# Two-layer cross-attention and feed-forward kernel: layer-1 row maxima subtracted through a transposed copy and a four-row selector

**Profiler page.** The page is one execution under the profiler, slowest core; times in us unless marked ns, Lnnn a source line. Parts: engine busy times, 40 slices in busy tenths (PEclk is TensorE's granted clock), DMA queues, the critical chain, the costliest instruction groups (busy, mean ns, idle before and its releaser), DMA issues.

```text
span 949.3 us, 28567 instructions
## 1 busy us (share of the span) xinstructions
PE 858.2 (90%) x10216; PEld 683.9 (72%) x10246; DVE 692.0 (73%) x1957; ACT 431.5 (45%) x1010; POOL 484.3 (51%) x992
## 2 busy tenths in 40 slices
PE   2998899998679997799999999999999999999973
PEld 1666566666469886587878878787888878888752
DVE  2777787888533555468888888888878888887865
ACT  1555555555225654234454544445444454544432
POOL 5454577878532223334555546455454655645241
PEclk9999999999679999899999999999999999999995
DMA  7664400000456653021121212112121211212120
GB/s 211 223 239 185 185 13 19 13 11 15 132 165 161 164 156 95 15 55 33 35 58 33 61 36 59 37 34 62 33 60 36 55 41 34 63 33 56 27 54 10
DMA packets 57982, 71.37 MB, mean 75 GB/s; under 512 B 8050, under 2 KB 34546, under 8 KB 57842
## 3 DMA queue, kind: packets, MB, share of 16 engines
q1 hardware_dynamic: 43842, 45.48, 18.7%
q10 hardware_dynamic: 11952, 19.86, 5.6%
q0 software_dynamic: 2048, 4.20, 1.5%
HBM read 45.13 MB, written 24.38 MB: 73 GB/s over the span
## 4 chain that ended last, share of the span: by engine, by line
PE 80%; DVE 10%; issue 3%; DMA 2%; ACT 2%; POOL 1%; SPq 0%; ACTq 0%; POOLq 0%; DVEq 0%
PE psum L1569 8%; PE psum L1499 7%; PE psum L1586 7%; PE psum L1548 7%; PE psum L1490 6%; PE psum L1528 6%; PE psum L853 4%; PE psum L1574 4%; PE psum L843 3%; PE psum L1597 3%; PE psum L354 3%; PE psum L359 3%; PE psum L371 2%; PE psum L1559 2%; PE psum L378 1%
## 5 line engine op out<-in xcount | busy, mean ns | idle before, releaser
L1744 ACT ACTIVATE a_pT<-psum 128x512 f32<-128x512 f32 x128 | 69.5, 594 | 54.8 <-PE psum L1574 54.8
L459 ACT ACTIVATE l_pT<-psum 128x512 f32<-128x512 f32 x128 | 72.9, 598 | 40.4 <-PE psum L359 35.4
L1499 PEld LDWEIGHTS psum<-a_cTm,a_Wk 128*128 128x128 f32 x512 | 63.5, 196 | 30.0 <-issue 27.2
L1341 POOL TENSOR_TENSOR f_hd<-f_hmc,f_wmean 128x1 f32<-128x1 f32 x32 | 6.7, 211 | 151.6 <-DVE f_hr L2002 151.6
L573 DVE TENSOR_REDUCE l_mx<-psum 128x4 bf16<-128x512 f32 x128 | 81.9, 681 | 1.2 <-PE psum L345 1.0
L1889 DVE TENSOR_REDUCE a_mxf<-psum 128x4 f32<-128x512 f32 x128 | 81.1, 674 | 1.4 <-PE psum L1559 1.4
L1569 PE MATMUL psum<-a_qT,a_kT 64*128 64x128 f32 x1024 | 75.3, 287 | 5.1 <-ACT a_v L1766 1.1
L1499 PE MATMUL psum<-a_cTm,a_Wk 128*128 128x128 f32 x512 | 74.7, 291 | 3.4 <-POOL a_cTm L1298 2.7
L1490 PEld LDWEIGHTS psum<-a_xT,a_Wq 128*128 128x128 f32 x512 | 64.5, 192 | 15.2 <-issue 14.3
L1569 PEld LDWEIGHTS psum<-a_qT,a_kT 64*128 64x128 f32 x1024 | 63.0, 190 | 14.6 <-issue 14.2
L1877 DVE TENSOR_TENSOR a_kT<-psum,a_nkm 128x512 f32<-128x512 f32 x64 | 42.5, 664 | 40.7 <-PE psum L1499 40.7
(11 more groups left out here) (298 smaller groups left out, 2211.3 us busy)
## 6 DMA issues: line engine op xcount, KB each, us to landing
sorted_x<-r_zeros ACTq DMA_DIRECT2D x12, 1408.0 KB, 5.9
a_r_all<-a_r_rows SPq DMA_DIRECT2D x64, 256.0 KB, 4.1
e_w<-in_E_W1b SPq DMA_DIRECT2D x39, 258.0 KB, 2.8
e_xt<-sorted_x SPq DMA_DIRECT2D x39, 64.0 KB, 2.4
sorted_y<-e_yt ACTq DMA_DIRECT2D x39, 64.0 KB, 2.6
a_cin<-in_ctx SPq DMA_DIRECT2D x32, 64.0 KB, 3.8
out<-f_x SPq DMA_DIRECT2D x32, 64.0 KB, 3.3
x_res<-in_x SPq DMA_DIRECT2D x1, 512.0 KB, 5.6
```

The costliest lines, as they stand in the source:

```text
L459: nc.scalar.activation(pT[:, k, :], tp[k], ACT.Exp, scale=SCALE).then_inc(exp_ready, 1)
L1499: last = nc.tensor.matmul(bank[:, i * S:(i + 1) * S], Wk[:, 4 * half + i, :], cTm[:, b % 2, :], start=True, stop=True)
L1744: nc.scalar.activation(pT[:, 2 * half + e, :], tp[e], ACT.Exp, scale=SCALE).then_inc(exp_ready, 1)
```

**Starting point.**

| | us |
|---|---|
| time, median of 3 (lowest to highest) | 951.37 (950.8 to 953.16) |
| profiled execution: its time / its span | 950.98 / 949.3 |
| PE busy, of the span | 858.2 (90%) |
| PEld (weight loads) | 683.9 (72%) |
| DVE | 692.0 (73%) |
| ACT | 431.5 (45%) |
| POOL | 484.3 (51%) |
| PE's share of the chain that ended last | 80% |

**Reference program.**

```python
q = xn @ Wq
kv = cn @ Wkv
k, v = jnp.split(kv, 2, axis=-1)
q, k, v = (to_heads(q), to_heads(k), to_heads(v))
k = jnp.concatenate((nk, k), axis=2)
v = jnp.concatenate((nv, v), axis=2)
sim = jnp.einsum('bhid,bhjd->bhij', q * scale, k)
sim = jnp.where(mfull, sim, max_neg)
attn = jax.nn.softmax(sim, axis=-1)
out = jnp.einsum('bhij,bhjd->bhid', attn, v)
```

**Patch.** In layer 1, the 16 products per batch of a broadcast column of `mx` with the 128x128 negative identity are replaced. A new step `max_rows` multiplies four columns of `mx` with the bf16 identity, twice for each half, which puts the maxima of eight heads as rows 0 to 3 and 64 to 67 of a bank of scores; ACT copies these 68 rows to SBUF (`max_copy`). The subtraction is then a product that reads only four partitions: `row_sel`, a constant that is -1 in one row, with the four rows of `mxT`. Its two row groups alternate, as the score products do. The scores wait for that copy. For the first half of batch b+1, `max_rows` stands on TensorE between `weighted(b, 1)` and `keys(b+1, 1)` and `max_copy` on ACT between `null_copy(b)` and `h_scale`; for the second half they stand after `values(b, 0)` and `v_copy(b, 0)`. The constants are made once on GpSimd in layer 0, and some setup semaphores are merged.

```diff
+    def rows_part(g):
+        ident, row4 = c["ident"], c["row4"]
+        nc.gpsimd.tensor_tensor(row4[:], ident[:, 0:4], ident[:, 32:36], ALU.add).then_inc(ready, 1)
+        for i in (2, 3):
+            g.wait_ge(ready, 9 + i)
+            nc.gpsimd.tensor_tensor(row4[:], row4[:], ident[:, 32 * i:32 * i + 4], ALU.add).then_inc(ready, 1)
+        g.wait_ge(ready, 13)
+        nc.gpsimd.tensor_scalar(c["row_sel"][:], row4[:].unsqueeze(2).broadcast_to([P, 4, P]), -1.0, None, ALU.mult).then_inc(ready, 1)
...
+    mxT = sb("mxT", [HD + Q4, 2, S], BF16)
...
+        def max_rows(b, half):
+            pe.wait_ge(mx_ready, 2 * b + half + 1)
+            if b == 0 and half == 0:
+                pe.wait_ge(consts["ready"], consts["rows_ready"])
+            wait(pe, exp_ready, 2 * (2 * b + half))
+            for e in range(2):
+                hh = 8 * half + 4 * e
+                last = nc.tensor.matmul(tp[0][HD * e:HD * e + 4, 0:S], mx[:, b % 2, hh:hh + 4], identb[:],
+                                        start=True, stop=True, skip_group_check=True)
+            last.then_inc(mt_done, 1)
+
         def scores(b, half):
-            pe.wait_ge(mx_ready, 2 * b + half + 1)
-            wait(pe, exp_ready, 2 * (2 * b + half))
+            pe.wait_ge(mxT_ready, 2 * b + half + 1)
             for i in range(4):
                 for e in range(2):
                     r, p = slice(e * HD, (e + 1) * HD), 4 * half + i
                     nc.tensor.matmul(tp[e][:, i * S:(i + 1) * S], kT[r, b % 2, p, :], qT[r, b % 2, p, :],
                                      start=(i == 0), stop=False, skip_group_check=True)
-            for e in range(2):
-                for i in range(4):
-                    hh = 8 * half + 4 * e + i
-                    last = nc.tensor.matmul(tp[e][:, i * S:(i + 1) * S], mx[:, b % 2, hh:hh + 1].to_broadcast([P, P]), negI[:],
-                                            start=False, stop=(i == 3), skip_group_check=True)
+            for i in range(4):
+                for e in range(2):
+                    last = nc.tensor.matmul(tp[e][:, i * S:(i + 1) * S], row_sel[HD * e:HD * e + 4, i, :],
+                                            mxT[HD * e:HD * e + 4, half, :], start=False, stop=(i == 3), skip_group_check=True)
             last.then_inc(t_done, 1)
...
+            if b == 0:
+                max_rows(0, 0)
             scores(b, 0)
...
             if b >= 1:
                 values(b, 0)
+            max_rows(b, 1)
             if more:
                 keys(b + 1, 0)
...
             weighted(b, 1)
             if more:
+                max_rows(b + 1, 0)
                 keys(b + 1, 1)
...
+        def max_copy(b, half):
+            act.wait_ge(mt_done, 2 * b + half + 1)
+            wait(act, t_done, 2 * (b - 1) + half + 1)
+            nc.scalar.copy(mxT[:, half, :], tp[0][0:HD + Q4, 0:S]).then_inc(mxT_ready, 1)
...
             if b >= 1:
                 v_copy(b, 0)
+            max_copy(b, 1)
             if f is not None:
                 gate_tanh(f)
...
             null_copy(b)
+            if more:
+                max_copy(b + 1, 0)
             if f is not None:
                 h_scale(f)
                 h_copy(f)
```

More of the change, by code:

```diff
@@ L116, in attention_routing_block @@
     w_in = sem("l0_w_in")
-    ones_set = sem("l0_ones_set")
     x0_ld = sem("l0_x0_ld")
@@ L174, in pool_part @@
     def pool_part(g, after_setup, before_last):
-        nc.gpsimd.memset(v[:, :, :, HD:], 1.0).then_inc(ones_set, 1)
+        nc.gpsimd.memset(v[:, :, :, HD:], 1.0).then_inc(cst, 1)
         g.wait_ge(w_in, N_W)
@@ L252, in pool_part @@
         x_norm(1, 1)
+        consts["rows_part"](g)
         setup_rest()
@@ L502, in vector_part @@
         dve.wait_ge(w_in, N_W)
-        dve.wait_ge(ones_set, 1)
+        dve.wait_ge(cst, consts["v_ones"])
         def x_stats(b, s):
@@ L653, in make_consts @@
     c = dict(ready=ready, ident=sb("ident", [P, P]), negI=sb("negI", [P, P], BF16), identb=sb("identb", [P, P], BF16),
-             mask=sb("head_rows", [P, 16]), mask4=sb("group_rows", [P, 4]), minus_half=sb("minus_half", [P, 32]), half=sb("half", [P, 32]))
+             mask=sb("head_rows", [P, 16]), mask4=sb("group_rows", [P, 4]), minus_half=sb("minus_half", [P, 32]), half=sb("half", [P, 32]),
+             row4=sb("row4", [P, 4]), row_sel=sb("row_sel", [P, 4, P], BF16))
     def pool_part(g):
@@ L677, in pool_part @@
             nc.gpsimd.tensor_tensor(c["mask4"][:], c["mask4"][:], c["mask"][:, 4 * i:4 * i + 4], ALU.add).then_inc(ready, 1)
+    def rows_part(g):
[6 more added lines that the diff above has]
+        nc.gpsimd.tensor_scalar(c["row_sel"][:], row4[:].unsqueeze(2).broadcast_to([P, 4, P]), -1.0, None, ALU.mult).then_inc(ready, 1)
     c["n_ready"] = 9
+    c["v_ones"] = 10
+    c["rows_ready"] = 14
     c["pool_part"] = pool_part
+    c["rows_part"] = rows_part
     return c
@@ L1084, in fsem @@
         return ctx.enter_context(nc.semaphore("f_" + name))
-    negI, ident, identb, minus_half = consts["negI"], consts["ident"], consts["identb"], consts["minus_half"]
+    row_sel, ident, identb, minus_half = consts["row_sel"], consts["ident"], consts["identb"], consts["minus_half"]
     Wq, Wk, WqT = sb("Wq", [P, NP, P]), sb("Wk", [P, NP, P]), sb("WqT", [P, NP, D])
@@ L1131, in attention_ffn_block @@
     x4 = fb("x4", [P, 2, D])
-    w_in, p_set, nv_set, setup_done = sem("w_in"), sem("p_set"), sem("nv_set"), sem("setup_done")
-    sa_done, sa_read = sem("sa_done"), sem("sa_read")
+    w_in, p_set, setup_done = sem("w_in"), sem("p_set"), sem("setup_done")
+    NV_SET, SA_READ, MASKS = 4, 5, 6
+    sa_done = sem("sa_done")
     cin_ld = [sem(f"cin_ld{s}") for s in range(2)]
@@ L1143, in attention_ffn_block @@
     max_done, mxf_ready, mx_ready = sem("max_done"), sem("mxf_ready"), sem("mx_ready")
+    mt_done, mxT_ready = sem("mt_done"), sem("mxT_ready")
     t_done, exp_ready, dn_ready, pn_ready = sem("t_done"), sem("exp_ready"), sem("dn_ready"), sem("pn_ready")
@@ L1346, in null_weights @@
             nc.gpsimd.tensor_tensor(wT[:, b % 2, :], nullT[:], rT[:], ALU.mult).then_inc(wT_ready, 1)
-        g.wait_ge(setup_done, 1)
+        g.wait_ge(setup_done, MASKS)
         null_keys(0)
@@ L1415, in prepare @@
                     nc.vector.tensor_copy(nv_blocks[rows, first:first + 3 * (P + G) + 1:P + G],
-                                          nv_col[rows, :].broadcast_to([HD, Q4])).then_inc(nv_set, 1)
+                                          nv_col[rows, :].broadcast_to([HD, Q4])).then_inc(setup_done, 1)
         def tensor(self, pe, bank_free):
@@ L1423, in tensor @@
                 nc.tensor.matmul(psum[:, 7, h_:h_ + 5:4], WqT[:, p, :], nk[:], start=True, stop=True)
-            pe.wait_ge(nv_set, 4)
+            pe.wait_ge(setup_done, NV_SET)
             for p in range(NP):
@@ L1432, in vector @@
             nc.vector.tensor_copy(Wn[:], psum[:, 7, 0:H])
-            nc.vector.tensor_copy(NO[:], psum[:, 7, P:P + D]).then_inc(sa_read, 1)
+            nc.vector.tensor_copy(NO[:], psum[:, 7, P:P + D]).then_inc(setup_done, 1)
             nc.vector.tensor_scalar(nk_neg[:], nk_col[:], -1.0, None, ALU.mult)
@@ L1437, in wait_free @@
         def wait_free(self, pe):
-            pe.wait_ge(sa_read, 1)
+            pe.wait_ge(setup_done, SA_READ)
         def masks(self, dve, part):
@@ L1447, in tensor_part @@
         pe.wait_ge(*before[0])
-        pe.wait_ge(setup_done, 1)
+        pe.wait_ge(setup_done, MASKS)
         def first_transpose():
@@ L1715, in scalar_part @@
         act.wait_ge(w_in, N_W)
-        act.wait_ge(setup_done, 1)
+        act.wait_ge(setup_done, MASKS)
         def first_context():
@@ L1798, in scalar_part @@
                 xc_copy(b, b + 1 if more else None, f)
+            if b == 0:
+                max_copy(0, 0)
             exps(b, 0)
```

**Predicted.** TensorE was taken to bound layer 1's 16.66 us period. A gain of 0 to 0.3 us after transposes, against a 0.25 to 0.35 us stall, gave +0.15 us on 29 to 32 batches, about +4.5 us: 956 us, range 943 to 967.

**Outcome.** New time over old: 1.0125, so slower.

The changed kernel takes 964.42 us (median of 4, 961.37 to 964.63) against 952.26 us: the ratio is 1.0125 with a 95% interval of 1.0107 to 1.0142, slower by 12.2 us. The profiled execution took 961.37 us with a span of 958.4 us, 9.1 us more than the span of before. Its mean granted TensorE clock is 0.963; the other three executions have 0.960 to 0.961 and spans of 962.3 to 962.8 us. PE is busy for 871.3 us (before 858.2), ACT for 445.0 us (before 431.5), DVE is unchanged at 691.9 us.

What follows compares the result with a forecast made beforehand.

Steps and rivals of the forecast that it cites:

- The cost of the transposing products: TensorE, layer 1: two short products per half with changes of shape around them, 0.2 to 0.3 us per half, 0.5 per batch.
- The saving of the subtraction: TensorE, both halves: four-row products cost like 64-row ones, 0.33 for 0.56 us, without shape changes; 0.45 to 0.8 us per batch.
- The new wait: Next batch's max_copy ahead of h_scale on ACT delays GpSimd's rounding, so TensorE stalls 0.25 to 0.35 us per batch.
- The rival: No shape change after scores, transposes 0.1 us per half, rounding hidden: 0.3 us per batch gained, 942 us; chance of faster 0.25.

**Why the prediction got the direction right and the size too small.**

The forecast was 956 us, slower by half a per cent, with a range of 943 to 967 us. Measured were 964.4 us, slower by 12.2 us: the direction and the range held, and the rise was 2.7 times the forecast one.

**Main cause.** Two things: a longer period, about 7 us, and a slower start of layer 1, the other 5 to 6 us of the timed rise. Every period of layer 1 grew from 16.66 to 16.885 us, 0.225 us on 31 periods or 7 us: on TensorE four transposing products per batch cost 0.36 us (added alone, they made the period 17.02 us), the smaller subtraction gives back 0.31 us (alone, 16.35 us), and an idle time of 0.185 us is new (with the copy moved behind the feed-forward's scaling, 16.70 us). These sum to 0.235 us. The other part comes once, at the start of layer 1, where TensorE waits 0.89 us for the first copy and its granted clock then stays low for longer. With batch 0 alone subtracting as before, the ratio fell from 1.0125 to 1.0062, while the period stayed at 16.88 us. The trace of the changed kernel shows less of this part than the timed executions do: its first weighted product comes 3.4 us later, counted from layer 1's first bf16 score product, the first maximum product.

Per period the forecast was +0.15 us and the measured change +0.225 us. That these are near each other is partly luck: the saving was put too high by 0.14 us or more, and the cost of the transposing products and the idle time were put too high by 0.14 us and by 0.06 to 0.16 us, which cancels much of it.

**The cost of the transposing products** was put at 0.5 us per batch. It was 0.36 us: a group of two takes 0.15 us to the start of the next, with little gap around it. Added alone they cost 11.9 us in time (963.25 us), nearly as much as the whole change.

**The saving of the subtraction** was the step that failed most. It was put at 0.45 to 0.8 us per batch, by taking the second half's 0.56 us for both halves, and on the reasoning that four-row products follow the 64-row score products without a gap. It was 0.31 us. In the first half the full products took only 0.46 us to the next group, which is full too; with that small group they went from 0.66 to 0.57 us. In the second half the eight products are as short as hoped, 0.33 us up to the next group where full products took 0.56 us. But the change from 64-row to 4-row operands costs as much as the change from 64-row to full ones did: 1.09 us from the first score product to the first subtraction, before and after. With the selector and the rows padded to 64 the same step took 0.99 us, and the following one 0.23 in place of 0.33 us; the period fell by 0.325 us to 16.56 us, and the time to 951.1 us, level with the kernel before. With these rows the saving comes to about 0.63 us (0.31 and 0.325), which is inside the forecast range: what failed is that four-row operands cost no change of rows. The Trainium skill, "TensorEngine Tiling (Array Packing)", section "Key Properties", says that a change of tiling mode, and not merely of tile, drains TensorE, and its section "Available Configurations" has 64-row and 32-row tiles as different modes. By that rule the four-row products, if they run as 32-row tiles, leave the mode of their neighbours on both sides; the trace agrees in that each change between 64-row and 4-row operands costs 0.10 us.

**The new wait** was forecast through its whole chain: copy on ScalarE, `h_scale` over 1 us later, rounding on GpSimd 1 us later, TensorE idle before `h_transposes`. All of that is in the trace, `h_scale` later by 1.15 us and GpSimd idle for 1.00 us; only the end was smaller, 0.18 to 0.19 us idle where 0.25 to 0.35 us were forecast. Moving the copy behind `h_scale` removed it.

**The start was left out.** The forecast multiplied the steady period and took nothing for batch 0, where no other product covers the way from TensorE through ScalarE and back. TensorE waits 0.89 us there. From 392 to 404 us the granted clock is 0.57 in the changed kernel and 0.86 in the kernel before, and the first weighted product starts 15.4 us after the first maximum product in place of 12.0 us. With batch 0 subtracted as before it was 0.86 and 12.2 us again. The kernel with only the transposing products added, which has them in batch 0 too but waits for no copy, took 12.4 us; the four others that wait for the copy (0.84 to 0.89 us) took 13.6 to 17.2 us. In the three traces without the wait the granted clock stays at 0.50 for about 3 us there; in the five with it, for about 7 us twice (both with 64-row operands), 10 us twice and 17 us once. So it is the wait and not the added products. Why nearly the same wait goes with such different lengths is open: there is one trace of each kernel. The Trainium skill, "TensorE: Matmul & The Clock Gate", section "What's actually happening", says that the clock gate follows how busy TensorE has been of late; here the rows agree in that the granted clock stands at 0.50 from 396 to 400 us, after the wait, where it was at 1.00 in the kernel before.

**What stays open is the size of the start in time.** The trace of the changed kernel shows 9.1 us: 6.4 us between the first and the last weighted product, 2.5 us ahead of the first (3.4 us of slower start, less 0.9 us because layer 1 begins earlier in this trace), 0.2 us behind. The timed rise is 12.2 us. The three other executions have a mean granted clock lower by 0.002 to 0.003 and spans longer by about 4 us, which fits a longer stretch at the lower clock, but no trace of those shows where it lies. That the start is worth 6 us in time rests on the timed ratios and not on a row: the spans of the traces with and without the wait, 958.4 and 956.2 us, differ by 2.2 us. A second estimate takes from each kernel's timed change what its trace shows between the first and the last weighted product. It leaves 5.8 us for the changed kernel, 3.6 us for the one with the copy moved behind the scaling, whose start is as slow (15.5 us), 2 to 3 us for the two with 64-row operands (13.6 and 13.7 us), 5.9 us for the one that transposes and copies the maxima in batch 0 alone (17.2 us), and 0 and 1 us for the two without the wait (12.2 and 12.4 us). So the start costs time, and how much is known only to within some 2 us.

**The rival** of the forecast, that the four-row products cost no change of shape and the rounding hides, 942 us, did not happen; but the kernel with 64-row operands and the copy behind `h_scale` has a period of 16.38 us and took 945.1 us, 0.7% under the kernel before. Smaller subtraction products can pay here; the four-row operands, the place of the copy and the start decided that they did not.

**What to carry to other kernels.**

Where small products stand next to 64-row ones, try the neighbours' number of rows, even if most rows are zeros: here 64 rows in place of 4 took the time from 1.0125 to 1.0003 of the kernel before. When an engine's result is moved onto a path through another engine, look at what stands behind it in that engine's fixed order, and follow that chain to where the bounding engine wants it: here a copy of 0.26 us moved a scaling by 1.15 us. After a sum by periods look at the first one too, where nothing overlaps: a wait of 0.89 us there, and the lower clock that went with it, cost 3.4 us in the trace and up to about 6 us by the timed medians.

**What the runs showed of the hardware.**

- A change between 64-row and 4-row operands on TensorE costs 0.10 us: with 64 rows the step from the scores to the subtraction fell from 1.09 to 0.99 us, and that from the subtraction to the next 64-row products from 0.33 to 0.23 us. Where full products follow, nothing is gained behind the subtraction (0.32 us to the next group with 64 rows and with 4).
- ScalarE takes 0.27 us to copy 128 partitions and 0.26 us for 68 of them.
- A single wait of TensorE of 0.84 to 0.89 us, at about the time its granted clock fell to 0.50, went with 7 to 17 us at that level in five traces; in three traces without the wait it was about 3 us.
